# The last expert group's layer norm, taken tile by tile on VectorE with one store for each tile

## The edit

The last group gets a VectorE sequence of its own, in which additions, statistics, normalising and the two affine steps of different tiles are interleaved. A tile is finished by two operations with a per-row scalar and a whole tile as operands: (res - mean) * gamma, and (that) * 1/std + beta. ScalarE takes the root of each tile by itself. GpSimd has no part in the last group's norm. SyncE stores 256 KB for each tile. Each tile has its own 6 statistics.

```diff
+        tile_stats = sb("tile_stats", [P, GT, 6])
...
-                store(ALL - 1, True)
+                for t in range(GT):
+                    sp.wait_ge(out_ready, (NG - 1) * GT + t + 1)
+                    sp.dma_start(tile_of(rows_out, NG - 1)[:, t], res[:, t]).then_inc(out_stored, 16)
+                sp.wait_ge(out_stored, (ALL - 1) * 16 + GT * 16)
...
-                finish(ALL - 1)
...
                     if more is None:
-                        deviations(g)
+                        for t in range(GT):
+                            act.wait_ge(var_ready, NG + t)
+                            nc.scalar.activation(std[:, t:t + 1], mv[:, t, 1:2], ACT.Sqrt, bias=eps12[:]).then_inc(std_ready, 1)
...
+                def last_group(g):
+                    def add(t):
+                        dve.wait_ge(acc_ready, g * GT + t + 1)
+                        nc.vector.tensor_tensor(res[:, t], acc[t][:], res[:, t], ALU.add).then_inc(acc_taken, 1)
+                    def statistics(t):
+                        dve.wait_ge(acc_taken, g * GT + GT + t + 1)
+                        nc.vector.bn_stats(tile_stats[:, t], res[:, t]).then_inc(tile_stats_ready, 1)
+                    def aggregate(t):
+                        dve.wait_ge(tile_stats_ready, t + 1)
+                        nc.vector.bn_aggr(mv[:, t], tile_stats[:, t]).then_inc(var_ready, 1)
+                    def centre(t):
+                        dve.wait_ge(var_ready, NG + t)
+                        nc.vector.scalar_tensor_tensor(res[:, t], res[:, t], mv[:, t, 0:1], gamma[:], ALU.subtract, ALU.mult).then_inc(centred, 1)
+                    def inverse(t):
+                        dve.wait_ge(std_ready, NG + t)
+                        nc.vector.reciprocal(rstd[:, t:t + 1], std[:, t:t + 1]).then_inc(r_ready, 1)
+                    def shift(t):
+                        dve.wait_ge(r_ready, NG + t)
+                        dve.wait_ge(centred, t + 1)
+                        nc.vector.scalar_tensor_tensor(res[:, t], res[:, t], rstd[:, t:t + 1], beta[:], ALU.mult, ALU.add).then_inc(out_ready, 1)
+                    dve.wait_ge(res_ready, g + 1)
+                    add(0); add(1); statistics(0); add(2); aggregate(0); statistics(1)
+                    centre(0); aggregate(1); add(3); inverse(0); statistics(2); centre(1)
+                    shift(0); aggregate(2); inverse(1); statistics(3); centre(2); shift(1)
+                    aggregate(3); inverse(2); shift(2); centre(3); inverse(3); shift(3)
...
-                    epilogue(g)
                     if more is None:
-                        moments(g, range(GT))
-                        invert(g)
-                        for t in range(GT):
-                            normalise(g, t)
+                        last_group(g)
+                    else:
+                        epilogue(g)
```

More of the change, by code:

```diff
@@ L1450, in feeds @@
         idle, act_idle, idle_v, r_ready, set_up, norm_loaded = (sem(n) for n in ("idle", "act_idle", "dve_idle", "r_ready", "set_up", "norm_loaded"))
+        tile_stats_ready, centred = sem("tile_stats_ready"), sem("centred")
         tile_of = lambda ap, g: ap.rearrange("(g t p) d -> g p t d", t=GT, p=P)[ds(g, 1)].rearrange("a p t d -> p (a t) d")
@@ L1749, in normalise @@
                     nc.vector.tensor_scalar(res[:, t], res[:, t], mv[:, t, 0:1], rstd[:, t:t + 1], ALU.subtract, ALU.mult).then_inc(y_ready, 1)
+                def last_group(g):
[19 more added lines that the diff above has]
+                    dve.wait_ge(res_ready, g + 1)
+                    add(0)
+                    add(1)
+                    statistics(0)
+                    add(2)
+                    aggregate(0)
+                    statistics(1)
+                    centre(0)
+                    aggregate(1)
+                    add(3)
+                    inverse(0)
+                    statistics(2)
+                    centre(1)
+                    shift(0)
+                    aggregate(2)
+                    inverse(1)
+                    statistics(3)
+                    centre(2)
+                    shift(1)
+                    aggregate(3)
+                    inverse(2)
+                    shift(2)
+                    centre(3)
+                    inverse(3)
+                    shift(3)
                 def body(g, n, ex, more):
```

## The computation

```python
h = jax.nn.gelu(jnp.einsum('bsh,bhi->bsi', input_tensor, Wi_b) + bi_b[:, None, :], approximate=False)
o = jnp.einsum('bsi,bih->bsh', h, Wo_b) + bo_b[:, None, :]
r = o + input_tensor
mu = jnp.mean(r, axis=-1, keepdims=True)
var = jnp.mean(jnp.square(r - mu), axis=-1, keepdims=True)
y = (r - mu) * jax.lax.rsqrt(var + LN_EPS)
return y * g_b[:, None, :] + be_b[:, None, :]
```

## The kernel as it stood

| what | before |
|---|---|
| launch, median of 3 | 4293.38 us (4289.64 to 4297.3) |
| profiled launch | 4305.39 us |
| span of its profile | 4303.7 us |
| PE (TensorE matmul) busy | 4114.9 us, 96% |
| DVE (VectorE) busy | 2893.3 us, 67% |
| POOL (GpSimd) busy | 2503.5 us, 58% |
| ACT (ScalarE) busy | 2166.5 us, 50% |
| last matmul ends, counted from the span's start | 4280.65 us |

### Its profile

How to read it: one execution, slowest core, us unless ns; L and a number is a source line. 1 busy time by engine, 2 the same in 40 slices (tenths; PEclk the granted TensorE clock), 3 DMA queues, 4 the chain that set the end, 5 groups by cost and what they waited for, 6 DMA issues and landing times. The chain is left out here.

```text
span 4303.7 us, 100470 instructions
## 1 busy us (share of the span) xinstructions
PE 4114.9 (96%) x36439; PEld 3298.8 (77%) x36439; DVE 2893.3 (67%) x5862; ACT 2166.5 (50%) x3119; POOL 2503.5 (58%) x997
## 2 busy tenths in 40 slices
PE   6799979999999999999999998889999999999997
PEld 3477758888888888888888887767777787787876
DVE  6465559999989989999899996734444443344333
ACT  5322248888878888888888885311111111111111
POOL 1332259999999999999999996500000053136312
PEclk8799979999999999999999999989999999999999
DMA  8444389999999999999999986921100021012100
GB/s 291 171 167 152 142 287 348 326 346 333 331 317 336 326 343 337 347 332 335 323 348 338 337 317 211 307 61 38 50 29 29 30 79 64 30 54 88 56 30 30
DMA packets 320838, 905.33 MB, mean 210 GB/s; under 512 B 40016, under 2 KB 146528, under 8 KB 251056
## 3 DMA queue, kind: packets, MB, share of 16 engines
q1 hardware_dynamic: 309584, 867.45, 59.0%
q0 software_dynamic: 11104, 36.02, 2.7%
HBM read 792.18 MB, written 111.16 MB: 210 GB/s over the span
## 5 line engine op out<-in xcount | busy, mean ns | idle before, releaser
L940 POOL TENSOR_TENSOR unit<-unit,mask 128x1920 f32<-128x1920 f32 x512 | 1962.1, 3877 | 156.5 <-DMA unit<-in_bias 82.5
L1096 DVE CUSTOM_DVE_ANT_0 unit<-score_ps,unit 128x1024 f32<-128x1024 f32 x1024 | 1247.4, 1218 | 143.2 <-PE score_ps L961 84.4
L1037 ACT ACTIVATE unit<-unit,neg_max 128x2048 f32<-128x2048 f32 x512 | 1027.8, 2007 | 19.3 <-DVE neg_max L1111 19.3
L976 PE MATMUL turn_ps<-eye,unit 128*128 128x128 f32 x8192 | 999.8, 276 | 0.9 <-ACT unit L1037 0.6
L976 PEld LDWEIGHTS turn_ps<-eye,unit 128*128 128x128 f32 x8192 | 915.1, 142 | 104.3 <-DVE probs_t L1118 29.1
L1044 ACT COPY probs_t<-turn_ps 128x512 f32<-128x512 f32 x1280 | 720.0, 584 | 352.9 <-PE turn_ps L976 352.9
L1607 PE MATMUL ff_fp<-ff_ht,w 128*128 128x512 f32 x3072 | 764.6, 397 | 20.3 <-DVE ff_ht L1714 12.9
L1619 PE MATMUL ff_acc<-w,ff_hid 128*128 128x512 f32 x3072 | 758.4, 396 | 1.2 <-DVE ff_hid L1725 1.2
L1607 PEld LDWEIGHTS ff_fp<-ff_ht,w 128*128 128x128 f32 x3072 | 574.5, 188 | 164.1 <-DVE ff_ht L1714 13.3
L1619 PEld LDWEIGHTS ff_acc<-w,ff_hid 128*128 128x128 f32 x3072 | 576.9, 188 | 141.7 <-issue 1.6
L961 PE MATMUL score_ps<-k_stack,q_stack 128*128 128x512 f32 x2048 | 622.0, 425 | 43.6 <-DVE part_max L1096 27.5
(11 more groups left out here) (216 smaller groups left out, 3205.4 us busy)
## 6 DMA issues: line engine op xcount, KB each, us to landing
unit<-in_bias SPq DMA_DIRECT2D x512, 1024.0 KB, 9.9
mask<-mask_dram SPq DMA_DIRECT2D x128, 512.0 KB, 8.0
q_stack<-q_dram SPq DMA_DIRECT2D x512, 64.0 KB, 5.5
k_stack<-k_dram SPq DMA_DIRECT2D x128, 256.0 KB, 7.9
mask_dram<-mask_bf SPq DMA_DIRECT2D x32, 512.0 KB, 3.9
q_dram<-qk_parts SPq DMA_DIRECT2D x32, 512.0 KB, 3.1
k_dram<-qk_parts SPq DMA_DIRECT2D x32, 512.0 KB, 2.8
ff_res<-x_dram SPq DMA_DIRECT2D x16, 1024.0 KB, 5.7
```

The costliest lines, as they stand in the source:

```text
L940: nc.gpsimd.tensor_tensor(unit[u][:, 0:POOLED], unit[u][:, 0:POOLED], mask[r % 2][:, 0:POOLED], ALU.add).then_inc(unit_masked, 1)
L976: last = nc.tensor.transpose(at[:, kk * P:(kk + 1) * P], src[:, keys], keep.eye[:])
L1037: nc.scalar.activation(unit[u][:], unit[u][:], ACT.Exp, bias=neg_max[:, u:u + 1], accum_out=total[:, t, h:h + 1]).then_inc(exp_done, 1)
L1096: nc.vector.tensor_tensor_reduce(out=unit[u][:, cols], in0=score_ps[half][:], in1=unit[u][:, cols], scale=1.0, scalar=LOWEST, op0=ALU.add, ...
```

## Forecast, written ahead of the run

TensorE was taken to bound the kernel up to its last matmul, with the change acting on the tail behind it. Savings of 5.9 + 1.9 = 7.8 us gave 4293.4 - 7.8 = 4285.6 us, between 4280 and 4291.

## On the chip

New time over old: 0.9968, so close to no change.

| | before | after |
|---|---|---|
| launch, median of 20 | 4293.7 us | 4283.22 us |
| profiled launch / its span | 4305.39 / 4303.7 us | 4293.78 / 4292.1 us |
| tail | 25.04 us | 13.39 us |

The tail is the name here for the stretch from the start of the first of the last four additions to the end of the span. The ratio after to before is 0.9968, with a 95% interval of 0.9959 to 0.9978: faster by 0.22% to 0.41%, 9.4 to 17.6 us. The medians differ by 10.5 us. Launches of one kernel spread over more than 20 us, twice what the change brings, so what follows is read from the tail of each trace. The tail begins at 4278.66 us before and at 4278.71 after. It lost 25.04 - 13.39 = 11.65 us, and that fits the timed difference.

The account below looks back on a forecast made before the run.

Parts of the forecast that it names:

- the place: Tail behind the last matmul: VectorE, GpSimd, the 1 MB store and the close all lie on the path setting the end.
- the price of a scalar-and-tile operation: Last group's norm on VectorE: nearest such operation took 0.749 us; the sum used 0.71 us per whole-tile operation, gap included.
- The feared case: VectorE tail: scalar-and-tile operations take over 2 us each, eating the saving and giving 4297 us; chance of slower 0.03.
- the length of the VectorE sequence: Tail from first addition to last tile: 13.3 us, ready near 4292.0, 5.9 us earlier than before.
- the close of the program: After the last store lands: span closes about 1.5 us later, with no saving counted there.
- the landing: Last store, 256 KB instead of 1 MB: lands in 2.4 us instead of 4.3, 1.9 less.
- The three terms: Tail: last tile 5.9 us earlier, close unchanged at about 1.5 us, last store's landing 1.9 us shorter.
- the side: Whole kernel: 0.18% saving; chances 0.57 within 0.2%, 0.40 faster by over 0.2%, 0.03 slower.
- a bound 0.8 us away: Whole kernel: the 0.2% bound is 8.6 us, just over the forecast saving of 7.8 us.

## Looking back

### Why the prediction was right and wrong

The main cause of the measured outcome: the last group's gamma and beta left GpSimd. Eight GpSimd operations in series, 11.0 us from the start of the first to the end of the last, gave way to VectorE operations of 0.74 us, and with them went GpSimd's closing drain from the end of the program. With that part alone, in the old order (all additions, then all statistics, then the rest) and with one store, the tail, from the last group's first addition to the end, fell from 25.04 to 17.28 us, 7.76 of the 11.65 us that the whole change saved, and the kernel ran at 0.998 of the time before (0.9966 to 0.9995). Of the 7.76 us, 6.65 are the earlier last tile (12.57 instead of 19.22 us after the first addition) and 1.11 the shorter close. Interleaving the tiles then took off another 1.6 us and the four smaller stores 2.3.

- **Right: the place.** The forecast was that only the stretch behind the last matmul counts, and that VectorE, GpSimd and the store lie one after the other on it. The first holds, and so does the order of VectorE and GpSimd; the store was not on the path before, as the item on the close shows. In both traces the stretch begins 4278.7 us into the span, and all that was gained there is 11.65 us; the timed ratio of 0.9968 (9.4 to 17.6 us) agrees.
- **Half right: the price of a scalar-and-tile operation.** The forecast named the 0.749 us of a similar one, and these took 0.73 to 0.75. Its sum did not use that price: all 16 whole-tile operations went in at 0.71 us, gap included. With 0.77 for these eight the sum would have been 0.5 us longer, and further off. The feared case, over 2 us each, did not come.
- **Wrong: the length of the VectorE sequence.** The forecast had 16 x 0.71 + 8 x 0.21 + 0.3 = 13.3 us, adding up durations with a gap of 0.02 us between operations. Measured: 10.96 us, 2.3 less. An operation that doesn't wait for the one in front of it starts about 0.09 us before that one is recorded as over: in the kernel after, a start follows an addition or a statistic by 0.58 to 0.63 us, a scalar-and-tile operation by 0.65 to 0.67, an aggregate by 0.09. So a covered 0.18 us operation costs half of itself, and there is no gap to add. The trace of before showed it: its statistics started at 4281.30 while the additions, 2.72 us from 4278.66, ran to 4281.38. The pace of the additions before, from which the estimate came in part, was that of TensorE: it finished the tiles 0.70 us apart, and the last three additions started 0.70 us apart. Interleaving hides the waits between dependent operations. In the old order an aggregate started 0.84 us behind its own statistic (4281.30 to 4282.14), where an operation that waits for nothing starts 0.6 us behind it; with gamma and beta on VectorE but the old order kept, the last tile was ready 1.6 us later (12.57 us).

  The Trainium skill says of this, in "VectorE: DVE Perf Modes", section "The DRAIN you can't avoid", that the next operation does not start until the pipeline is empty, and that one that is not held starts earlier. The trace agrees with the second in that operations that wait for nothing start 0.09 us before the recorded end of the one in front.
- **Wrong: the close of the program.** The forecast took the 1.5 us between the landing of the store and the end of the span for a fixed cost and kept it. Most of it was a wait for GpSimd's drain, the instruction that closes the engine's program, which ended 5.6 us behind GpSimd's last operation (4297.88 to about 4303.5) while the store had landed by 4302.3. With GpSimd idle at the end the close is 0.4 us, so 1.1 us more were saved. The landing of the store did not set the end before, and its size hid behind the same drain: with the stores split but GpSimd left in place the kernel took 0.9999 of the time before (0.9986 to 1.0011), though its last store had landed 3.6 us before the drain was over. And one small GpSimd operation, added behind the last tile of the kernel after, made the tail 4.8 us longer.

  The Trainium skill, in "PSUM — Partial Sum Buffer", section "Engine vs sequencer instructions", says that a drain waits for the engine to be fully idle. The traces agree in kind: each engine's drain in this last stage ends behind its last operation, on VectorE by less than 0.1 us and on GpSimd by 5.6 us.
- **Slightly wrong: the landing.** A store of 256 KB was put at the 2.4 us of another one; it took 2.0. The gain over the 1 MB store is 2.3 us rather than 1.9. It was measured by itself: with one store put back into the kernel after, the tail is 15.72 instead of 13.39 us.

The three terms add up: 2.3 + 1.1 + 0.4 = 3.8 us over the 7.8 us forecast, which is the 11.6 us of the traces. The forecast time of 4285.6 us lies 2.4 us above the measured median and the range held that median, but the side was wrong: 0.18% was read as most likely within 0.2%, and it was 0.32% (0.22% to 0.41%). That it is nearer than the 3.8 us of the terms is luck: launches spread over more than 20 us, and their medians happen to differ by 10.5 us, less than the 11.65 us of the traces. The path was right up to GpSimd's last operation, its close was not, and with the sum under-sized by a third the forecast fell on the wrong side of a bound 0.8 us away.

### What to carry to other kernels

Read the instructions that close a program or a stage as part of the critical path: an engine whose last operation comes late can hold the end by its drain, and then a faster store gives back nothing. Where such a drain ends behind the last landing, as GpSimd's did here, take that engine out of the last microseconds first, and only then cut the last store. For a row of independent VectorE operations, add up start-to-start distances from the timeline, not durations, and put dependent ones apart; take the distance from a place where the engine isn't paced by another.

### What the runs showed of the hardware that was not expected

- GpSimd's closing drain in the last stage ended 5.6 us after its last recorded operation in all six kernels: behind eight 128x512 operations before and with four stores, behind the one late 128x512 operation, and behind the 128x2048 addition in the three kernels in which GpSimd stopped early. VectorE's drain ended with its last operation: 4289.0 + 0.77 us against 4289.67 in the kernel after.
- The 5.6 us are not GpSimd's everywhere. The drains that close earlier stages of the kernel before end 0.4 and 2.8 us behind operations of the same kind and size (first pair: 515.9 against 515.5 us; second pair: 2805.6 against 2802.8):

```profile
514.18 1.34 POOL L607 TENSOR_TENSOR x_out<-x_out,ada_row 128x512 f32<-128x512 f32 x1
L561 POOLq DRAIN  x1: 1643/1643/1643, 514.3 to 514.3; - x1
2801.57 1.27 POOL L1192 TENSOR_TENSOR w<-w_raw,w 128x512 fp32r<-128x512 f32 x1
L1244 POOLq DRAIN  x1: 3920/3920/3920, 2801.7 to 2801.7; - x1
```

What sets the length was not tried and stays open; it has to be read for each stage.
- VectorE's old normalising operation took about 0.54 us when it started ahead of GpSimd's first multiplication and 1.49 to 1.52 us when it started behind it, with GpSimd at work beside it. GpSimd's first two multiplications, which ran in part beside VectorE, took 1.40 and 1.44 us, the last two 1.26. It did not set the time here, as GpSimd's eight operations in series ended last. The cause was not tried.
- A 1 MB store took 4.3 us from issue to landing, a 256 KB store behind the last matmuls 2.0, where other stores of 256 KB earlier in the kernel took 2.4. A quarter of the bytes takes almost half of the time.
